# Cross attention written out batch by batch, with the products of a key tile in two blocks of 256 queries

### What does this kernel compute?

```python
scores = jnp.einsum('bhqd,bhkd->bhqk', q, k) / jnp.sqrt(jnp.float32(D_K))
scores = jnp.where(mask, scores, jnp.float32(-1000000000.0))
attn = jax.nn.softmax(scores, axis=-1)
out = jnp.einsum('bhqk,bhkd->bhqd', attn, v)
```

### What does the change do?

The loop over batches becomes straight code on SyncE, ScalarE, VectorE, and TensorE's path without a mask; TensorE branches once, on the sum of all flags, and keeps a loop for the path with a mask. The products of a tile become two blocks of 256 queries, one ahead of the next tile's third score, and one behind it. `shift_rows` moves from behind the products of tile 11 to behind those of tile 10.

```diff
-TURN, NATURAL_STEP, ROWS_STEP = NKT - 3, 3, NKT - 2
+TURN, NATURAL_STEP, ROWS_STEP = NKT - 3, 3, NKT - 3
...
-            with sp.Fori(0, B) as b:
+            for b in range(B):
...
-            def products(b, g, sr, j):
-
-                r = min(P, KEYS - P * j)
-
-                sr.wait_released(sr.n - (HG - 1))
-                if j == 0:
+            def products(b, g, sr, j, side, scores_since):
+
+                r, cols = min(P, KEYS - P * j), slice(side * S // 2, (side + 1) * S // 2)
+                if side == 0:
+                    sr.wait_released(sr.n - scores_since)
+                if j == 0 and side == 0:
 
                     pe.wait_ge(pv_copied, b * NG + g + 1)
                 for hh in range(HG):
-                    last = mm(pv[32 * hh:32 * hh + VW, :], v_aug[0:r, g, j, hh, :],
-                              probs[0:r, (g * NKT + j) % 2, hh, :], start=j == 0, stop=j == NKT - 1)
-                last.then_inc(pv_done, 1)
+                    last = mm(pv[32 * hh:32 * hh + VW, cols], v_aug[0:r, g, j, hh, :],
+                              probs[0:r, (g * NKT + j) % 2, hh, cols], start=j == 0 and side == 0,
+                              stop=j == NKT - 1, skip_group_check=True)
+                if side == 1:
+                    last.then_inc(pv_done, 1)
...
                 score(sr, g, 1, j, masked)
                 chunk(mr, at, units, 0, masked)
+                if products_of is not None:
+                    products(*products_of, side=0, scores_since=2)
                 score(sr, g, 2, j, masked)
                 chunk(mr, at + 1, units, 1, masked)
+                if products_of is not None:
+                    products(*products_of, side=1, scores_since=3)
...
                         if j == NKT - 1:
-                            rows_in_place(sr, sr.n - 1, b * NG + g + 1)
+                            rows_in_place(sr, rows_at, b * NG + g + 1)
...
-                        opened = next_scores(sr, mr, *after, units, at, masked)
-                        products(b, g, sr, j)
+                        opened = next_scores(sr, mr, *after, units, at, masked, (b, g, sr, j))
                         if j == ROWS_STEP:
                             shift_rows(sr, b * NG + g + 1)
+                            rows_at = sr.n
...
-            with pe.Fori(0, B) as b:
-                with pe.If(pe.value_load(either[0:1, bass.ds(b, 1)])):
+            with pe.If(pe.value_load(flags[0:1, 0:1])):
+                with pe.Fori(0, B) as b:
                     heads_of_batch(b, opened, True)
-                with pe.Else():
+            with pe.Else():
+                for b in range(B):
                     heads_of_batch(b, opened, False)
...
-            with act.Fori(0, B) as b:
+            for b in range(B):
...
-            with dve.Fori(0, B) as b:
+            for b in range(B):
```

More of the change, by code:

```diff
@@ L669, in cross_phase @@
         mask_exp = sb("mask_exp", [P, TT, KP], BF16)
-        flags, either = sb("flags", [1, B + 1], I32), sb("either", [1, B], I32)
+        flags = sb("flags", [1, B], I32)
         probs = sb("probs", [P, 2, HG, S])
@@ L683, in cross_phase @@
         setup, dve_steps, waits_apart = sem("setup"), sem("dve_steps"), sem("waits_apart")
-        KQV = 16 * (6 + 2)
+        KQV, FLAG_SUMS = 16 * (6 + 2), B.bit_length() - 1
         block = ctx.enter_context(nc.Block())
@@ L707, in _ @@
             sp.dma_start(flags[0:1, 0:B], scr["flag"]).then_inc(flag_dma, 16)
-            sp.dma_start(flags[0:1, B:B + 1], scr["flag"][0:1, 0:1]).then_inc(flag_dma, 16)
             for stored in o_stored:
@@ L754, in _ @@
             pool.memset(neg_nat[:].bitcast(F32), 0.0).then_inc(setup, 1)
-            pool.wait_ge(flag_dma, 32)
-            pool.tensor_tensor(either[:], flags[:, 0:B], flags[:, 1:B + 1], ALU.add).then_inc(flags_ready, 1)
+            pool.wait_ge(flag_dma, 16)
+            n = B
+            while n > 1:
+                n //= 2
+                pool.tensor_tensor(flags[:, 0:n], flags[:, 0:n], flags[:, n:2 * n], ALU.add).then_inc(flags_ready, 1)
+                pool.wait_ge(flags_ready, FLAG_SUMS - n.bit_length() + 1)
         @block.tensor
@@ L762, in _ @@
             pe.wait_ge(ones_dma, 32)
-            pe.wait_ge(flags_ready, 1)
+            pe.wait_ge(flags_ready, FLAG_SUMS)
             def chunk(mr, at, g, e, masked):
@@ L813, in natural, with next_scores @@
                 last.then_inc(m_sems[0], 1)
-            def products(b, g, sr, j):
-                r = min(P, KEYS - P * j)
-                sr.wait_released(sr.n - (HG - 1))
-                if j == 0:
+            def products(b, g, sr, j, side, scores_since):
[3 more added lines that the diff above has]
+                if j == 0 and side == 0:
                     pe.wait_ge(pv_copied, b * NG + g + 1)
                 for hh in range(HG):
-                    last = mm(pv[32 * hh:32 * hh + VW, :], v_aug[0:r, g, j, hh, :],
-                              probs[0:r, (g * NKT + j) % 2, hh, :], start=j == 0, stop=j == NKT - 1)
-                last.then_inc(pv_done, 1)
-            def next_scores(sr, mr, g, j, units, at, masked):
+                    last = mm(pv[32 * hh:32 * hh + VW, cols], v_aug[0:r, g, j, hh, :],
[3 more added lines that the diff above has]
+                    last.then_inc(pv_done, 1)
+            def next_scores(sr, mr, g, j, units, at, masked, products_of=None):
                 score(sr, g, 0, j, masked)
```

### What did one profiled run look like?

How to read it: one execution, slowest core, us unless ns; L and a number is a source line. 1 busy time by engine, 2 the same in 40 slices (tenths; PEclk the granted TensorE clock), 3 DMA queues, 4 the chain that set the end, 5 groups by cost and what they waited for, 6 DMA issues and landing times. The chain is left out here.

```text
span 3467.4 us, 60453 instructions
## 1 busy us (share of the span) xinstructions
PE 2862.9 (83%) x16896; PEld 1718.0 (50%) x16897; DVE 2157.9 (62%) x5463; ACT 1782.9 (51%) x3207; POOL 298.1 (9%) x130
## 2 busy tenths in 40 slices
PE   6886799797979897979798477668888679999998
PEld 4664244333333343333343255544444468888887
DVE  3554467686867676868687377758888533333333
ACT  4453057675767566757576166746666322222222
POOL 1111000000000000000000276730000000000000
PEclk9998579897989888989898688869999799999999
DMA  6899413332423333233314344453333310000000
GB/s 251 343 366 321 98 30 74 71 78 50 84 63 74 75 55 94 55 92 57 90 37 95 100 149 141 137 148 86 85 85 85 114 50 24 25 24 25 24 29 26
DMA packets 130682, 339.12 MB, mean 98 GB/s; under 512 B 53203, under 2 KB 81411, under 8 KB 123267
## 3 DMA queue, kind: packets, MB, share of 16 engines
q1 hardware_dynamic: 125623, 321.22, 33.2%
q0 software_dynamic: 4816, 14.96, 1.4%
HBM read 205.04 MB, written 123.62 MB: 95 GB/s over the span
## 5 line engine op out<-in xcount | busy, mean ns | idle before, releaser
L949 DVE TENSOR_REDUCE cross_mx<-psum 128x1 f32<-128x400 f32 (+1 forms) x2126 | 1077.1, 568 | 453.3 <-PE psum L772 402.3
L932 ACT ACTIVATE cross_probs<-psum 128x512 f32<-128x512 f32 (+1 forms) x1664 | 872.8, 601 | 443.0 <-PE psum L786 436.8
L786 PE MATMUL psum<-cross_q_stack,cross_k_stack 50*128 50x512 f32 (+1 forms) x1667 | 660.7, 466 | 192.3 <-issue 96.6
L772 PE MATMUL psum<-cross_k_stack,cross_q_stack 50*128 50x400 f32 (+1 forms) x2126 | 742.9, 438 | 13.1
L786 PEld LDWEIGHTS psum<-cross_q_stack,cross_k_stack 50*128 50x128 f32 (+1 forms) x1667 | 314.4, 197 | 656.2 <-ACT cross_probs L932 395.4
L824 PE MATMUL psum<-cross_probs,cross_v_aug 128*17 128x512 f32 (+1 forms) x3328 | 489.8, 663 | 0.0
L772 PEld LDWEIGHTS psum<-cross_k_stack,cross_q_stack 50*128 50x128 f32 x2126 | 363.8, 203 | 147.1 <-DVE cross_mx L949 120.2
L1893 ACT ACTIVATE expert_h<-psum 128x512 f32<-128x512 f32 x192 | 114.5, 598 | 435.9 <-PE psum L1827 435.8
L1588 DVE CUSTOM_DVE_ANT_0 self_junk<-psum,causal_q 128x128 bf16<-128x128 f32 (+3 forms) x534 | 245.4, 488 | 42.0 <-PE psum L1462 28.8
L1571 ACT ACTIVATE self_probs<-psum 128x256 f32<-128x256 f32 (+3 forms) x512 | 196.0, 440 | 102.8 <-PE psum L1538 100.2
L1462 PE MATMUL psum<-self_k_stack,self_q_stack 96*128 96x128 bf16 (+3 forms) x534 | 161.4, 311 | 37.3 <-DMA self_vs<-scratch_vs 18.7
(11 more groups left out here) (196 smaller groups left out, 3831.1 us busy)
## 6 DMA issues: line engine op xcount, KB each, us to landing
cross_k_stack<-scratch_k SPq DMA_DIRECT2D x216, 200.2 KB, 7.4
scratch_k<-prep_k_part SPq DMA_DIRECT2D x32, 801.0 KB, 9.0
cross_q_stack<-scratch_q SPq DMA_DIRECT2D x36, 512.0 KB, 9.8
scratch_q<-prep_q_stack SPq DMA_DIRECT2D x8, 2048.0 KB, 13.2
cross_v_aug<-scratch_v SPq DMA_DIRECT2D x36, 442.0 KB, 11.4
cross_mask_max<-scratch_mask SPq DMA_DIRECT2D x9, 1602.0 KB, 6.6
cross_mask_exp<-scratch_mask SPq DMA_DIRECT2D x9, 1602.0 KB, 11.8
prep_ctx_sb<-ctx_t SPq DMA_DIRECT2D x9, 1601.0 KB, 16.7
```

Source lines behind the costliest of these rows:

```text
L772: mm(out, q_stack[half(e), 2 * g + pair, tt * P:(tt + 1) * P], k_stack[half(e), 2 * g + pair, lo:lo + w], start=not masked, stop=True, ski ...
L786: mm(bank[0:r, :], k_stack[half(hh), 2 * g + hh // 2, j * P:j * P + r], q_stack[half(hh), 2 * g + hh // 2, :], start=not masked, stop=True ...
L932: act.activation(probs[0:r, step % 2, hh, :], bank[0:r, :], ACT.Exp).then_inc(s_sems[1], 1)
L949: dve.tensor_reduce(mx[:, tt * HG + 2 * pair + e, c:c + 1], bank[:, 0:CHUNKS[c][1]], AX.X, ALU.max)\
```

### How long did it take before?

| | |
|---|---|
| median of 3 runs | 3479.71 us (3473.11 to 3480.84) |
| profiled execution, its own time | 3469.13 us |
| its span | 3467.4 us |
| busy: TensorE / VectorE / ScalarE | 2862.9 / 2157.9 / 1782.9 us |
| mean granted TensorE clock | 0.891 |
| scores of the cross attention, first and last start | 446.7 and 1898.0 us |

### What was expected?

TensorE's order was taken to set the cross attention's pace, with VectorE's maxima as floor, 32.4 us a group. 90 + 40 + 64, near 195 us, all on the path, gave 3280 us, 8 times in 10 between 3180 and 3380.

### Did it help?

Slower: a run takes 2.1% more time than it did.

The changed kernel takes 3541.89 us (median of 4 runs, 3536.11 to 3587.68) against 3479.35 us of the kernel before in the same comparison: a ratio of 1.0212, with a 95% interval of 1.0125 to 1.0299. It is slower; whether by 2%, the interval leaves open.

What follows compares the result with a forecast made beforehand.

Steps and rivals of the forecast that it cites:

- The step that straight code takes the pauses away: Cross attention, TensorE at the loop's turn: of 96.6 us of idle time nearly all gone, about 90 us.
- the third: Cross attention: half the products fill TensorE's wait for the last exponential; 2 us a group, earlier rows included, 64 us.
- twice the instructions: Products of a tile: sixteen shorter matmuls with twice the weight loads replace eight.
- The limit that the prediction set for this step: VectorE's floor of 32.4 us a group in the cross attention, said to allow about twice the 64 us.
- The second step: Cross attention: some 25 us behind each of seven pauses run a third slower at 1.2 GHz; 40 us come back.
- the example of the prediction itself: TensorE idle 13.82 us before one batch's first score; right behind it the clock at 0.50 for at least 10 us.
- The earlier rows: Rows of the maxima at a group's turn, 1.78 us of bare idle time; gain counted within the 64 us.
- The strongest way to be slower that the prediction named: Instructions come late, pauses stay; shorter products cost 0.2 us a tile over 416 tiles: about 3550 us; slower had chance 0.06.

### Why was the prediction wrong?

It forecast 3280 us, faster, from 90 us of pauses, 40 us of clock and 64 us of a better order. The kernel became slower, at 3541.89 us.

**The main cause is the order: a tile's products in two half blocks with a score between them.** With the products put back in one block behind the scores, and all else as changed, the kernel took 3314.91 us, 4.5% less than the kernel before; with the two half blocks next to each other 3344.52 us, and with one whole block between the second and the third score 3350.85 us. Only a score between two half blocks brings the time above 3500 us.

In the trace the loss lies in busy time. TensorE's idle time ahead of the scores and the products fell from 192.3 to 73.7 us, 118.6 less, and yet the cross attention became 42.6 us longer, so that its work took some 161 us more. The self attention added 22.6 us.

**The pauses.** The step that straight code takes the pauses away was right in its mechanism and its size: TensorE's idle time that nothing explains went from 96.6 us to none in the scores' rows, and it came back (99.0 us) where the loops were kept. The Trainium skill says so too: "Runtime: NRT & Kernel Launch", under "Instruction fetch mechanics", has instructions fetched ahead only in sequence, so that a taken branch out of the current window waits for a fetch. The trace agrees as far as it goes: the first score of a batch stood 13.82 us behind the loop's turn, and with straight code no idle time over 0.8 us is listed before a score or a product.

**The order.** The step that failed is the third, that "half of the products fills the time in which TensorE would wait for the last exponential", booked at 64 us of gain together with the earlier rows. The wait was moved and not filled. Before, it stood at a tile's third score, and almost only in tiles without extra chunks; now it stands at the first half block (911.32), with the same 0.27 us. In all it was 38.9 us before, ahead of scores, and 41.3 us after, ahead of products (the earlier rows gained 24.5 us of the 64, see below):

```profile
853.55 0.50 PE L786 MATMUL psum<-cross_q_stack,cross_k_stack 50*128 50x512 f32 x1 [0.27 <-ACT cross_probs L932]
L786 PE MATMUL psum<-cross_q_stack,cross_k_stack 50*128 50x512 f32 (+1 forms) x1667 | 660.7, 466 | 192.3 <-issue 96.6 <-ACT cross_q_stack L907 56.8 <-ACT cross_probs L932 38.9
```

(From the kernel before: a row of its timeline, and its scores with all releasers of their idle time.)

What the prediction allowed for, twice the instructions, was not the main cost: two half blocks one behind the other last 1.06 us, as one block did with 1.05. The cost appears at each change between scores and products. A half block followed by a score holds TensorE for 0.55 us, not 0.49, and a score with its chunk alone for 0.43 us (0.72 at the lower clock), where in a row of such pairs each follows the one ahead by 0.22 to 0.29 us (852.37, 852.66, 852.89 before the change). So a tile became longer instead of shorter: 2.72 and 3.12 us against 2.62 and 3.04 at the higher clock, 4.18 and 4.81 against 4.04 and 4.44 at the lower.

The limit that the prediction set for this step was also misread: a group of 39.5 us less VectorE's floor of 32.4 leaves 7.1 us, over three times the 2 us it took, and not "about twice"; only its 36.6 us without the group's turn leave that.

The Trainium skill has a reason for such a cost, without a price: "TensorEngine Tiling (Array Packing)", under "Key Properties", says that a change of the tiling mode drains the array. In this kernel scores use the array as two halves of rows and products as four strips of columns, so that the mode changes twice a tile before and four times after; the longer 0.55 and 0.43 us above agree with it, and no run counts the drain by itself.

**The clock.** The second step put the lower clock down to the pauses alone and booked 40 us of it as a gain. It failed too, for the clock was already down when the pause began, in the example of the prediction itself:

```profile
800.59 0.59 PE L786 MATMUL psum<-cross_q_stack,cross_k_stack 50*128 50x512 f32 x1 [1.77 <-ACT cross_q_stack L907]
...
802.01 1.91 PE L824 MATMUL psum<-cross_probs,cross_v_aug 65*17 65x512 f32 x8
817.74 0.78 PE L786 MATMUL psum<-cross_q_stack,cross_k_stack 50*128 50x512 f32 x1 [13.82 <-issue]
```

The block at 802.01, behind the wait for the rows of the maxima and ahead of the pause, takes the 1.91 us of the lower clock. Every fall of the clock in the cross attention before the change lies within 3 us of that wait of 1.77 us at a group's turn, and only 16 of the 62 low blocks are in a stretch that also holds a pause. With straight code, the earlier rows and one block, 20 blocks of 416 were low. Whether the missing pauses or the shorter wait for the rows (0.78 us in its longest piece) did that was not tried apart.

In the new order the share of the lower clock rose instead: 248 of 832 half blocks ran at 1.2 GHz, since a clock that had fallen about a group's turn mostly stayed down for 27 to 58 us, where the old order had it back after one to four blocks, also in straight code. In the cross attention the granted clock was the lower one for 351 us before, for 559 us after, and for 78 us with straight code and one block. Against the latter the sum closes, as an estimate. The mean interval from tile to tile in the timeline, turns included, is 3.04 us between two tiles at the higher clock and 4.63 us between two at the lower after the change, and 2.91 and 4.04 us there (the last from four intervals only). The longer tiles make 396 times 0.13 and 20 times 0.59, 63 us; the 104 tiles more at the lower clock make 104 times 1.59, 165 us; together 228 us, where the two cross attentions differ by 1494.1 less 1266.7, 227 us.

What it is in the order that keeps the clock down stays open. It isn't idle time that the profile lists: in the low stretch from 1431.00 to 1483.80 us TensorE is listed as busy for all 52.80 us. Nor is it that the score between the blocks is too little work: computed twice over, it left 31% of the half blocks low and the kernel took 3664.54 us. The long low stretches go with four changes between scores and products a tile, and the short ones with two, in all seven kernels that were traced; that the changes cause them is not shown.

**The earlier rows.** Booked in the same 64 us as the order. The scores' idle time behind ScalarE's copies of these rows went from 56.8 to 32.3 us, a gain of 24.5; what it does to the clock was not timed by itself.

**The self attention.** Missed altogether: its code is the same, and yet it took 417.5 us and not 394.9. In the changed kernel VectorE idles there for this long without a cause that the profile shows (us in total, times, longest us), where it was 3.1 us before:

```profile
DVE self_junk L1599 <- issue: 31.2, 35, 3.8
```

The self attention is still a loop. With the cross attention's loops kept it took 393.3 us, and in all kernels with straight code 414 to 421 us. So straight code in one phase (with TensorE's single branch) cost the loop of a later one some 20 us; by way of which engine's code was not tried.

The strongest way to be slower that the prediction named gave about 3550 us, near the 3541.89 measured, but by luck: it had the pauses stay, and they went; its 0.2 us a tile for the shorter blocks was about twice the 0.10 and 0.08 us by which a tile grew at the higher clock, for another reason; and it left out the clock.

### What carries over to other kernels?

Writing a loop out is worth its pauses where the trace shows them as idle time that nothing explains, and it was worth 151 us here once it stood alone with the earlier rows. Don't weave two kinds of matmul more finely to fill a short wait: the wait was 0.27 us a tile, each turn between the kinds cost its own time, and the longer tiles came with twice the share of the lower clock. Three changes in one step hid a gain of 4.5% in a net loss of 2.1%; time them apart. Before you put a slow clock down to a pause, look whether it fell ahead of the pause: here a wait of 1.77 us stood before each fall.

### What did the runs show of the hardware that was not expected?

- TensorE stayed at 1.2 GHz for 52.8 us (1431.00 to 1483.82) in which no idle time is listed before any of its matmuls. In the order of before, low stretches with no pause in them ended after 6.8 to 17.1 us.
- Sixteen matmuls of 256 columns with sixteen weight loads lasted as long as eight of 512 (1.06 and 1.05 us) as long as nothing else stood between them.
- A phase whose code was not touched became 22.6 us longer when the phase ahead of it was written out, in idle time of VectorE that nothing in the profile explains (31.2 us against 3.1).
